# A running softmax-like pooling kernel: the weighting and summing of the keys move to the next step, and ScalarE's guess of the norms moves to the end of its step

## The edit

GpSimd's `weigh_keys` now handles sequence n-1 at the very start of step n, instead of sequence n late in step n. VectorE's `pool_keys` also handles n-1, with its two halves placed inside the step: the first between `sum_weights(0)` and `subtract_log(0)`, the second after `attend` and `halve`, ahead of `block_max`. VectorE's two `finish` operations, `attend`, `tile_mean_var` and `radicand` change places. ScalarE's `guess` moves from the middle of its step to just ahead of `z_high` at the end, and `take_keys(1)` and `log_sum(1)` come before `normalise(2)`. No instruction is added or removed in the steady part.

```diff
 (ScalarE, k > 1)
                     normalise(1)
+                    weight(1)
                     log_sum(0)
-                    weight(1)
-                    guess()
                     take_keys(0)
                     share(0)
+                    take_keys(1)
+                    log_sum(1)
                     normalise(2)
-                    log_sum(1)
-                    take_keys(1)
                     share(1)
                     normalise(3)
                     take_value()
+                    guess()
                     z_high()
 (GpSimd)
                 def weigh_keys():
-                    if runs(n, 0):
-                        wait(pool, keys_done, 2 * n + 2)
-                        wait(pool, share_done, 2 * n + 2)
-                        pool.tensor_tensor(keys[:, i], keys[:, i], w[:, i], ALU.mult).then_inc(pin_done, 1)
+                    if runs(n, -1):
+                        j = (k - 1) % 2
+                        wait(pool, keys_done, 2 * n)
+                        wait(pool, share_done, 2 * n)
+                        pool.tensor_tensor(keys[:, j], keys[:, j], w[:, j], ALU.mult).then_inc(pin_done, 1)
...
                 if k > 0:
+                    weigh_keys()
                     z_low(1)
                     d_low(0)
                     quantise()
                     dequantise()
-                    weigh_keys()
                     attend()
 (VectorE)
                 def pool_keys(h):
-                    if runs(n, 0):
-                        wait(dve, pin_done, n + 1)
+                    if runs(n, -1):
+                        j = (k - 1) % 2
+                        wait(dve, pin_done, n)
                         if h == 1:
-                            wait(dve, attn1_done, n - 1)
-                        dve.tensor_tensor_scan(pooled[:, k % 2, h], keys[:, k % 2, h], zeros, 0.0, ALU.add, ALU.add).then_inc(pooled_done, 1)
+                            wait(dve, attn1_done, n - 2)
+                        dve.tensor_tensor_scan(pooled[:, j, h], keys[:, j, h], zeros, 0.0, ALU.add, ALU.add).then_inc(pooled_done, 1)
...
                 if 1 < k < B:
                     tile_stats()
+                    finish(0)
                     sum_weights(0)
-                    finish(0)
-                    tile_mean_var()
+                    pool_keys(0)
                     subtract_log(0)
                     sum_weights(1)
+                    finish(1)
+                    tile_mean_var()
                     radicand(0)
-                    finish(1)
+                    subtract_log(1)
                     radicand(1)
-                    subtract_log(1)
+                    attend()
                     halve()
-                    attend()
+                    pool_keys(1)
                     block_max()
                     block_scale(0)
                     refine(0)
                     block_scale(1)
                     refine(1)
                     block_scale(2)
-                    refine(2)
-                    pool_keys(0)
-                    refine(3)
-                    pool_keys(1)
-                    refine(4)
+                    for s in range(2, 5):
+                        refine(s)
                 if k >= B:
                     finish(0)
                     finish(1)
+                    pool_keys(0)
+                    pool_keys(1)
                     attend()
```

More of the change, by code:

```diff
@@ L1194, in step @@
                     sum_weights(0)
+                    pool_keys(0)
                     tile_stats(4)
-                    tile_stats(5)
                     sum_weights(1)
                     subtract_log(0)
+                    pool_keys(1)
+                    tile_stats(5)
+                    subtract_log(1)
                     tile_stats(6)
                     tile_mean_var(4)
-                    subtract_log(1)
                     tile_mean_var(5)
@@ L1214, in step @@
                     halve()
[L1215 to L1218, removed]
+                    for s in range(5):
                         refine(s)
```

## What the kernel has to compute

```python
xn = layernorm(x)                                  # no gain
h = layer_norm(xn, gamma, beta)
keys = h @ Wk.T + bk
values = h @ Wv.T + bv
key_att = keys @ Wka.T + bka
w = exp(key_att / 16)
w = w / cumsum(w, axis=1)                          # along the 512 tokens
pooled = cumsum(w * keys, axis=1)
attn = pooled * values
ffn = mx_quantized(xn) @ mx_quantized(weight).T + bias   # blocks of 32 on an fp6 grid
out = x + attn + ffn
```

## Baseline

| | |
|---|---|
| time, median of 3 runs | 473.46 us (473.22 to 473.9) |
| the profiled execution | 473.65 us, span 471.9 us |
| TensorE, matmuls | 404.0 us busy (86%) |
| VectorE (DVE) | 388.8 us busy (82%) |
| GpSimd (POOL) | 380.2 us busy (81%) |
| ScalarE (ACT) | 318.6 us busy (68%) |
| chain that ended last | DVE 34%, PE 19%, ACT 18%, issue 14%, POOL 9% |

### Its profile

One profiled execution on the slowest core, in us unless ns is written; L12 is line 12 of the kernel. 1 busy time (PEld: TensorE's weight loads), 2 busy tenths in 40 slices (PEclk: granted clock), 3 DMA queues, 4 the chain that ended last, 5 costly groups with the idle time before them and its releaser, 6 DMA issues.

```text
span 471.9 us, 7793 instructions
## 1 busy us (share of the span) xinstructions
PE 404.0 (86%) x2293; PEld 234.2 (50%) x2293; DVE 388.8 (82%) x803; ACT 318.6 (68%) x511; POOL 380.2 (81%) x215
## 2 busy tenths in 40 slices
PE   4666668998899879998999979997999989999996
PEld 2432335554545545554455544553555545555554
DVE  4776999896898969887998878887889978888773
ACT  2372667786677578875777777775777878888550
POOL 3476697986899868886989868888888969999941
PEclk9579689999999999999999999999999989999999
DMA  5903546687566647777466667767465565667532
GB/s 167 311 1 90 109 85 179 164 179 178 118 158 166 160 113 178 178 178 172 91 154 161 161 151 178 163 146 163 109 155 117 127 135 133 135 133 135 134 90 90
DMA packets 165396, 67.76 MB, mean 144 GB/s; under 512 B 131200, under 2 KB 165376, under 8 KB 165376
## 3 DMA queue, kind: packets, MB, share of 16 engines
q1 hardware_dynamic: 165376, 67.52, 61.3%
HBM read 18.22 MB, written 16.78 MB: 74 GB/s over the span
## 4 chain that ended last, share of the span: by engine, by line
DVE 34%; PE 19%; ACT 18%; issue 14%; POOL 9%; DVEq 3%; DMA 1%; ACTq 0%; SPq 0%; POOLq 0%
DVE bn L1003 9%; POOL keys L854 8%; ACT w L666 6%; DVE sums L1064 6%; DVE sums L1069 5%; DVE pooled L1077 4%; PE product L450 3%; PE product L449 3%; PE product L448 3%; ACT sums L661 3%; ACT w L642 3%; DVE zero_bank L1098 2%; ACT z L675 2%; ACT keys L649 2%; DVE xs L1092 2%
## 5 line engine op out<-in xcount | busy, mean ns | idle before, releaser
L448 PE MATMUL product<-z_turned,w_hi 128*128 128x512 f16 x320 | 123.8, 387 | 22.9 <-ACT keys L649 22.7
L449 PE MATMUL product<-z_turned,w_hi 128*128 128x512 f16 x320 | 124.0, 387 | 0.0
L450 PE MATMUL product<-z_turned,w_lo 128*128 128x512 f16 x320 | 123.6, 386 | 0.0
L854 POOL TENSOR_TENSOR keys<-keys,w 128x1024 f32<-128x1024 f32 x32 | 75.6, 2362 | 54.2 <-ACT w L666 54.0
L661 ACT ACTIVATE sums<-sums 128x512 f32<-128x512 f32 x64 | 40.0, 624 | 72.8 <-DVE sums L1064 72.8
L1077 DVE TENSOR_TENSOR_SCAN pooled<-keys,zero_bank 128x512 f32<-128x512 f32 x64 | 75.3, 1208 | 11.4 <-POOL keys L854 9.3
L1064 DVE TENSOR_TENSOR_SCAN sums<-w,zero_bank 128x512 f32<-128x512 f32 x64 | 77.8, 1216 | 5.8 <-DVE bn L1003 4.3
L675 ACT ACTIVATE z<-xs,z_bias,rs 128x256 f32 (+1 forms) x120 | 67.5, 589 | 5.3 <-DVE z_bias L1051 5.3
L466 PE MATMUL result_bank<-w_hi,d_turned 128*128 128x256 f16 x256 | 71.0, 277 | 0.0
L467 PE MATMUL result_bank<-w_hi,d_turned 128*128 128x256 f16 x256 | 70.8, 277 | 0.0
L468 PE MATMUL result_bank<-w_lo,d_turned 128*128 128x256 f16 x256 | 70.6, 276 | 0.0
(11 more groups left out here) (109 smaller groups left out, 667.3 us busy)
## 6 DMA issues: line engine op xcount, KB each, us to landing
xs<-in_L_attn_hidden_states SPq DMA_DIRECT2D x32, 512.0 KB, 4.8
result<-xs SPq DMA_DIRECT2D x31, 512.0 KB, 4.9
d_turned<-d_parts SPq DMA_TRANSPOSE x32, 4.7
result<-xs SPq DMA_DIRECT2D x2, 256.0 KB, 2.6
z_turned<-z_parts SPq DMA_TRANSPOSE x30, 4.4
wka_nat<-in_L_attn_Wka SPq DMA_DIRECT2D x1, 256.0 KB, 2.9
w_nat<-in_L_attn_Wk SPq DMA_DIRECT2D x1, 256.0 KB, 3.5
w_nat<-in_L_ffn_weight SPq DMA_DIRECT2D x1, 256.0 KB, 5.5
```

What stands on the lines that cost most here:

```text
L448: pe.matmul(bank[:], w_hi[m][:, f, rows], turned[:, 0, :, f], start=(f == 0), stop=False)
L449: pe.matmul(bank[:], w_hi[m][:, f, rows], turned[:, 1, :, f], start=False, stop=False)
L450: last = pe.matmul(bank[:], w_lo[m][:, f, rows], turned[:, 0, :, f], start=False, stop=(f == H - 1))
L854: pool.tensor_tensor(keys[:, i], keys[:, i], w[:, i], ALU.mult).then_inc(pin_done, 1)
```

## Expected

No engine full; a ring of handoffs between engines was taken to set the step. Group steps' 14 us and ordinary steps' 6 us, called about 19 us, gave 453.5 us; 2 us kept back made 455.5, range 447 to 465 us.

## Timing with the edit

The kernel after takes 430.85 us (median of 4 runs, 430.57 to 431.06), the kernel before in the same job 473.44 us.

A forecast was written before the change was run, and what follows sets the result against it.

The forecast's parts named there:

- The two parts I named: ScalarE's guess at its step's end, six group steps giving 14 us; pool_keys filling VectorE's waits, some 24 ordinary steps giving 6 us.
- the ring: VectorE's sums, ScalarE's logarithm and share, GpSimd's weighting, VectorE's key sums, next step: said to set the 12.70 us ordinary step.
- The term for ordinary steps: pool_keys fills VectorE's waits; 0.25 us of a step counted, not 0.9; some 24 steps give 6 us.
- TensorE's 11.83 us: TensorE's work in a 12.70 us ordinary step, called close beneath, the reason for counting only 0.25 us.
- both of the waits I named: VectorE in ordinary steps: about 0.6 us for z ahead of block maximum, 0.2 to 0.3 us for the second logarithm.
- My count of 24: Some 24 ordinary steps, each expected to gain 0.25 us, together 6 us.
- The group steps: Guess at ScalarE's end removes its 2.20 us wait; 15.85 us falls to some 13.4, by 2.4; six give 14 us.
- The two terms: Group steps' 14 us and ordinary steps' 6 us, put together as about 19 us with rounding down.
- The 2 us that I kept back for new waits: Added to the sum's 453.5 us, giving the 455.5 us forecast.
- The new ring that I feared: Later GpSimd quantising, attention product, TensorE's turning back, finish(0): 0.5 us longer in ordinary steps, no group gain, 485 us; slower 0.04.

## Looking back

### Why the prediction was right in direction and wrong in size

The main cause of the 42.6 us: VectorE's waits for ScalarE were filled with other work, or went with the earlier logarithm in the group steps (one step in four, with the inverse norms in it). The waits were for logarithms and for z, the normalised rows that `block_max` reads. VectorE worked 388.8 us before and 387.9 us after, while its idle time fell from 83.1 to 40.9 us. That such a wait costs the kernel nearly its full size is shown by runs that bring it back into the kernel after:

| kernel | VectorE waits for logarithms, for z (us, whole kernel) | time, us | above the kernel after |
|---|---|---|---|
| after | 1.2, none | 430.85 | |
| ScalarE's guess back in the middle of its step | 19.4, none | 449.65 | 18.8 |
| both halves of the keys' sum ahead of the first log difference | 1.2, 16.3 | 446.19 | 15.3 |
| keys moved, but ahead of neither wait | 24.9, 16.3 | 470.69 | 39.8 |
| keys put back into their own step | 23.5, 16.4 | 464.18 | 33.3 |

In the last row these waits grow by 38.7 us, but others shrink: VectorE's whole idle time is 74.3 us there, 33.4 us more than after.

- **"The change makes it faster" was right.** The two parts I named are the two that pay: the guess at the end of ScalarE's step and the keys in the next step.
- **The mechanism I named for the keys was wrong.** I said that a ring of handoffs through GpSimd's weighting of the keys set the step, and that the change cut it. With the weighting and the sums moved into the next step, so that the ring is cut, but the sums placed behind the second sum of the weights, where VectorE has no wait, the kernel took 470.69 us. That is 6.5 us more than with the ring left whole and the same two waits open (464.18 us). What set the step is VectorE's own list plus its waits for ScalarE. The trace before hinted at it: VectorE had waited for the weighted keys three times in the whole kernel, and for ScalarE in nearly every step.
- **What the move into the next step is for.** The keys of the same step come too late to fill the wait for z, as these lines of the kernel before show:

```profile
250.07 2.37 POOL L854 TENSOR_TENSOR keys<-keys,w 128x1024 f32<-128x1024 f32 x1 [1.07 <-ACT w L666]
...
250.45 1.23 DVE L1098 TENSOR_REDUCE zero_bank<-z 128x32 f32<-128x1024 f32 x1 [0.62 <-ACT z L675]
...
252.47 2.33 DVE L1077 TENSOR_TENSOR_SCAN pooled<-keys,zero_bank 128x512 f32<-128x512 f32 x2
```

  The wait for z ended at 250.45 us, the weighting only at 252.44 us, just before VectorE took it up. So the keys were nearly late as it was, and with the other waits filled by other work the ring might have come to bind; no run tried that.
- **The term for ordinary steps failed most.** I read about 0.9 us of waits in a step and then counted 0.25, because TensorE's 11.83 us seemed "close beneath". 12.70 - 11.83 is 0.87 us, so that argument left room for nearly all of it. Measured by the distance of GpSimd's attention products, 1.1 us came off each, close to VectorE's three waits in such a step: 0.62 us for z, 0.32 us for the second logarithm, and 0.21 us that `sum_weights(0)` had stood behind the statistics. Nor does the keys' sum fill both of the waits I named. Its second half fills that for z; `tile_mean_var` now covers the second logarithm and `finish(0)` the statistics. The first half stands where `finish(0)` had been, and without it 0.70 us open there. My count of 24 was too high; 17 steps outside the group steps gained so much, 19 us against my 6.
- **TensorE's busy time was a poor floor.** I took its 11.83 us in an ordinary step for one, and these steps now last 11.65 us. Its matmul records last 0.38 us but start every 0.22 us, so each interruption of the stream adds a tail to the busy time. The Trainium skill warns of it in "Perfetto Trace Analysis", section Identifying the Most-Contended Engine: matmul busy time is no good measure of how near a kernel is to the limit, since matmuls are pipelined, while for VectorE, ScalarE and GpSimd occupancy is a fair one. The trace agrees: the same 2293 matmuls count 404.0 us busy before and 395.2 us after, while VectorE's busy time hardly moved, 388.8 and 387.9 us.
- **The group steps were undersized as well.** I took one down to VectorE's work and gaps, 13.4 us, a gain of 2.4 us each. VectorE's own group step did come to 12.89 us from its statistics to the next ones. But this extra work no longer made the others late: GpSimd's attention products went on at 11.66 us, and only 0.4 us show a step later. Their distance in a group step fell by 3.8 us, 23 us in six. Four steps of VectorE are 11.17 + 11.62 + 11.30 + 12.89 = 46.98 us, where they had been 54; the longer group step is made up by its shorter neighbours.
- **The guess itself was sized well.** I gave the group steps 14 us for it. Moved alone in the kernel before, it took 458.14 us, 15.4 us less; put back into the kernel after, 449.65 us, 18.8 us more. So it is worth 36 to 44% of the whole. The rest, 24 to 27 us, comes with the keys' move and VectorE's new order together; taking back the keys' move alone costs more, 33.3 us, because it also leaves open the wait that the new order makes where `finish(0)` had stood.
- **The sum itself.** The two terms, 14 and 6 us, add up to 20 us and give the 453.5 us, not the "about 19" that I wrote. The 2 us that I kept back for new waits did not show.
- **The new ring that I feared did not show.** GpSimd's quantising now comes later, and could have made TensorE's turning back late, and with it VectorE's `finish`. It cost nothing: between 100 and 350 us of the kernel after VectorE waited 0.7 us in all for TensorE's turning back.
- **ScalarE's other swaps do nothing in the kernel after.** Undone there, they gave 430.19 us, although ScalarE then waits 39.8 us for VectorE's sums instead of 8.6.

The kernel with the keys back in their step and VectorE's other new places takes 464.18 us, 6 us more than the kernel before with the guess alone moved. Most of this can be read from the traces. Four steps take 52.35 us in the first and 51.43 us in the second. VectorE's waits in an ordinary step are 0.70 + 0.62 us in the first and 0.21 + 0.32 + 0.62 us in the second, so by this estimate 4 x 0.17 = 0.7 of the 0.9 us are that difference. No run tested it.

What stays open is which of VectorE, TensorE and GpSimd would now yield if one of them had less to do; all three are full to within 2.5% in the steady part. GpSimd's list looks like the nearest floor: between 100 and 350 us of the kernel after it waited 1.9 us in all, and its attention products stand 11.65 us apart. No run gave it less to do.

### What to carry to other kernels

When several in-order engines are nearly full, add up the waits of the engine on which every chain meets. Here nearly their whole sum in the steady part came back by reordering, not a cautious share of it; the limit to check it against is the longest list of any engine over a whole period of steps. Work left from the last step can fill a wait that this step's work reaches too late; here, moving it without putting it into a wait gave nothing. A step with more work need not set its own pace: here its shorter neighbours took it up once its waits were gone. And look at the place that a moved instruction leaves: the wait that it had covered opens again.

### What was not expected of the hardware

In four steps of the kernel after, VectorE, TensorE and GpSimd ran side by side at 45.81, 46.97 and 46.13 us busy in 46.98 us, and this closer packing slowed none of these large groups of instructions: the weighting of the keys took 2362 ns before and 2366 ns after, the keys' sum 1208 and 1201 ns, the weights' sum 1216 and 1209 ns.
